# A hybrid attention and FFN kernel: where the operands of TensorE begin in SBUF

## The chip, the cores and the metric

The kernel runs on one core of one Trainium2 chip. What counts is the time of one execution on the device in microseconds; several executions are timed and their median is taken. The profile shows one more execution, recorded by the hardware profiler. Engines are called PE (TensorE's matmuls), PEld (its weight loads), DVE (VectorE), ACT (ScalarE), POOL (GpSimd) and SP (SyncE, which issues most DMAs).

## What is computed

The input x has 2048 tokens of 512 numbers. The tokens are normalised to xn. From xn come s, a gated recurrent attention with 16 value heads, and g, a mixture of experts in which the two experts with the highest summed router logits serve all tokens. The output is x + s * silu(ffn). All numbers are float32. Cut to what matters:

```python
def reference(x, W_qkv, W_z, W_b, W_a, conv_w, ..., W_out, gate_w, w1, b1, w2, b2):
    xn = layernorm(x)
    q, k, v = split(silu(causal_conv(xn @ W_qkv, conv_w)))     # 8 key heads, 16 value heads of 128
    z, beta = xn @ W_z, sigmoid(xn @ W_b)
    g = -exp(A_log) * softplus(xn @ W_a + dt_bias)
    q, k = l2norm(q) * 128 ** -0.5, l2norm(k)
    for t in tokens:                                           # per head, S is 128 x 128
        S = S * exp(g[t])
        S = S + outer(k[t], (v[t] - k[t] @ S) * beta[t])
        o[t] = q[t] @ S
    s = (rmsnorm(o) * norm_weight * silu(z)) @ W_out           # 2048 -> 512
    sel = top2(sum over tokens of xn @ gate_w.T)               # of 8 experts
    rw = softmax((xn @ gate_w.T)[:, sel])
    ffn = sum over k of rw[:, k] * (gelu(xn @ w1[sel[k]] + b1) @ w2[sel[k]] + b2)
    return x + s * silu(ffn)
```

## The kernel before

**Precision.** A large product is made of three matmuls in the type float32r. Each operand is kept as a high part and a low part (`..._hi`, `..._lo`), and `split3` (lines 316 to 319) adds high times high, low times high and high times low in PSUM:

```python
def split3(pe, ps, lh, ll, rh, rl, first, last):
    pe.matmul(ps, lh, rh, start=first, stop=False)         # L317
    pe.matmul(ps, lh, rl, start=False, stop=False)         # L318
    return pe.matmul(ps, ll, rh, start=False, stop=last)   # L319
```

The first operand of a matmul is loaded as weights (128 columns, 512 bytes of each partition), the second streams through the array (512 or 256 columns, 2048 or 1024 bytes). While one matmul streams, the weights of the next are loaded. A profile row names operands in alphabetical order and leaves buffer numbers out, so a row doesn't tell which operand is which; the text does.

**Stages.** Up to about 190 us the tokens are loaded, normalised and turned into `xn_hi` and `xn_lo` (partition = feature), which stay in SBUF until the FFN ends. Then attention runs in 32 blocks, a block being one key head with its two value heads over 512 tokens. The blocks are pipelined: in one step (some 34 us) `attention_step` of the TensorE program issues, in a fixed order written out by hand, the projections of k and q for block st + 1, v0 for block st, v1 and z for block st - 1 and the recurrence of block st - 2. The recurrence goes in chunks of 128 tokens: `chain_keys` (L532, L540), `chain_solve` (L549), `chain_state` (L558), `chain_out` (L568), with VectorE and ScalarE between them; projections stand between these to fill the time.

- `project` (line 378): 12 matmuls, weights `w_hi[kind]`, `w_lo[kind]`, 512 columns of `xn_hi`, `xn_lo` streaming. In a step there are 12 each for k, q, v0 and v1.
- `project_z` (line 417): the other way round. 128 columns of `xn_hi`, `xn_lo` are the weights, 256 columns of `w_hi["z"]`, `w_lo["z"]` stream. 12 matmuls for each of four chunks in a step.
- The inverse that `chain_solve` needs is made over two steps: `pair_matrices` (L452), VectorE's CP, `store_blocks` and `load_blocks` (DMAs through DRAM into A_in), GpSimd's `eliminate` (L1758, L1760), `store_inverse` and `load_inverse` (L1911, DMAs through DRAM into VT), VectorE's `diagonal` (L1400), and TensorE's `join_y32` (L495) and what follows. SP issues these DMAs in the order of its program, among the loads of E (`load_growth`, L1866) and decb (`load_decay`).

From about 1190 us the FFN runs in 16 parts (two experts, eight parts of 256 hidden columns), each over four blocks of 512 tokens. `up` (L317 to L319 on `ffn_w`, `xn`) makes the hidden rows: 24 matmuls a block, the w1 part as weights, the tokens streaming. `down` uses 128 columns of the hidden rows `h_hi`, `h_lo` as weights and streams 512 columns of the w2 part: again 24 a block. `up` runs one block ahead of `down`. The weights of part n stand in buffer set n % 2 (`fw_rows`, line 251): names `ffn_w1_hi0` ... `ffn_w2_lo0` and `ffn_w1_hi1` ... `ffn_w2_lo1`. They are loaded into `ffn_raw`, and ScalarE (L1087) and GpSimd (L1799) split them into the high and the low part. The last stage, from about 1930 us, multiplies the attention's output with W_out.

**Layout.** `alloc` (line 98) takes from SBUF in the order of the calls, on the left from low addresses and with `side="right"` from high ones; a closed stage (`p1.close()`) gives its place to the next. Every address is thus fixed by the order and the sizes. These are the addresses of the built program, for what TensorE reads:

```text
                       before              after
                       begins  mod 512     begins  mod 512
xn_hi                  196576      480     196576      480
xn_lo                  163808      480     163808      480
w_hi, w_lo of k, q      21984..    480      21984..    480
w_hi, w_lo of v0        34336..     32      30176..    480
w_hi, w_lo of v1        42528..     32      38368..    480
w_hi, w_lo of z         46624..     32      42464..    480
kqT                     67712      128      68064      480
CP                      84096      128      84448      480
VT                     112384      256     112608      480
k_rem, U, qd, S, R     142080..    256     142304..    480
ffn_w, set 0            26080..    480      26080..    480
ffn_w, set 1           144896..      0     144864..    480
h_hi, h_lo              46560..    480      46560..    480
wo_hi, wo_lo, ogT          ..      480         ..      480
cst (identity)          16512      128      16512      128
```

Inside these tiles every operand begins at a multiple of 512 bytes from the tile's start (VT's and CP's 32-row pieces excepted). Of the tiles that DMAs fill in attention, E goes from 38432 (32 mod 256) to 34272 (224), decb from 157440 (0) to 157664 (224), VT from 0 to 224 mod 256; CP, which is stored, goes from 128 to 224. `ffn_raw` and `w_raw` are at 224 mod 256 in both, A_in at 0.

Of the kernel before, what the change touches and what calls it, by code (L numbers as in the profile page):

```python
# [6 lines left out]
P = 128  # L7
T, D = 2048, 512
KEY_HEADS, HEADS, HD = 8, 16, 128
KW = 4  # L10
# [4 lines left out]
SB = 512  # L15
NSB = T // SB
CPS = SB // P
REP = HEADS // KEY_HEADS
NCH = CPS * REP
# [5 lines left out]
KQ_LIFE = 4  # L25
# [3 lines left out]
ORDER = ("k", "q", "v0", "v1")  # L29
# [49 lines left out]
softplus_steps router_steps stats var shift xn xn_lo beta softplus router rows_zero  # L79
conv_k conv_q conv_v0 conv_v1 nk nk_eps inv_n c_neg c_rem q_eps CP E V_diag S_zero R S ms og w_lo_kq  # L80
half_pow rstd sw_lo k_len qd factor product solve_step w_lo_vz
# [7 lines left out]
def build(nc, x, small_w, group_w, conv_w, dt_bias, a_log, norm_w, w_out, w1, b1, w2, b2, const, where, og_dram, out):  # L89
# [4 lines left out]
    top = ExitStack()  # L94
    with top:
        S_ = {n: top.enter_context(nc.semaphore(n)) for n in SEMAPHORES}

        def alloc(ctx, name, free, dtype=f32, side="left"):
            return ctx.enter_context(nc.sbuf_tensor(name, [P, *free], dtype, side=side))
# [17 lines left out]
        att = ExitStack()  # L117
        w_hi, w_lo, cvx = {}, {}, {}
# [2 lines left out]
            w_hi[k] = alloc(att, f"w_hi_{k}", [ND, P], f32r)  # L121
        for k in ("k", "q"):
            w_lo[k] = alloc(att, f"w_lo_{k}", [ND, P], f32r)
        for k in ("k", "q"):
            cvx[k] = alloc(att, f"cvx_{k}", [SB + KW - 1])
        w_hi["v0"], w_lo["v0"] = (alloc(att, f"w_{n}_v0", [ND, P], f32r) for n in ("hi", "lo"))
        E = alloc(att, "E", [CPS, REP * P])
        w_hi["v1"], w_lo["v1"] = (alloc(att, f"w_{n}_v1", [ND, P], f32r) for n in ("hi", "lo"))
        w_hi["z"], w_lo["z"] = (alloc(att, f"w_{n}_z", [ND, REP * HD], f32r) for n in ("hi", "lo"))
        for k in ("v0", "v1"):  # L130
            cvx[k] = alloc(att, f"cvx_{k}", [SB + KW - 1])
        vS = alloc(att, "vS", [REP, SB])
        neg_beta = alloc(att, "neg_beta", [NT, HEADS])
        decay = alloc(att, "decay", [NT, HEADS])
        remain = alloc(att, "remain", [NT, HEADS])
        total = alloc(att, "total", [NT, HEADS])
        taps = alloc(att, "taps", [4 * KEY_HEADS, KW])
        powers = alloc(att, "powers", [2 * CPS])
        half_pow, neg_half_pow = powers[:, 0:CPS], powers[:, CPS:2 * CPS]

        p2 = ExitStack()
        kqT = alloc(p2, "kqT", [KQ_LIFE, CPS, 2, P])
        CP = alloc(p2, "CP", [5, NCH, P])
        norms = alloc(p2, "norms", [4, 2 * CPS])
        inv_n = alloc(p2, "inv_n", [CPS])
        roots = alloc(p2, "roots", [4, 2 * CPS])
        c_neg = alloc(p2, "c_neg", [4, CPS, REP])
        c_rem = alloc(p2, "c_rem", [4, CPS, REP])
        q_sq = alloc(p2, "q_sq", [4, CPS])
        ms = alloc(p2, "ms", [2, 2 * REP])  # L150
# [30 lines left out]
        p2b = ExitStack()  # L181
        A_in = alloc(p2b, "A_in", [B32 * B32])
        V = alloc(p2b, "V", [2, VM, B32])
        prod = alloc(p2b, "prod", [VM, B32])
        VT = alloc(p2b, "VT", [2, NCH, P])
        V64 = alloc(p2b, "V64", [NCH, 2 * B32])
        Y32 = alloc(p2b, "Y32", [NCH, B32])
# [31 lines left out]
        wo_lo = [alloc(top, f"wo_lo{m}", [HEADS // WO, D], f32r) for m in range(WO // 2)]  # L219
        wo_raw = alloc(top, "wo_raw", [HEADS // WO, D])  # L220
        og_in = [alloc(top, "og_in0", [HEADS * HD])]
        nw = alloc(top, "nw", [1])
        fw.update({(n, h, 1): alloc(top, f"ffn_w{n}_{h}1", [ND * FW], f32r) for n in (1, 2) for h in ("hi", "lo")})
        th3 = alloc(top, "th3", [D])
        xn_life.close()

        p4 = ExitStack()
# [45 lines left out]
        def Cn(b, ch):  # L273
            return CP[:, b % 2, ch, :]

        def PT(b, ch):
            return CP[:, 2 + b % 3, ch, :]

        def CnPT(b, ch):
            lo, hi = b % 2, 2 + b % 3  # L280
            return CP[:, lo:hi + 1:hi - lo, ch, :]

# [40 lines left out]
        def tensor(pe):  # L323
# [116 lines left out]
            def pair_matrices(st, half):  # L440
# [5 lines left out]
                elif half == 0 and st == 0:  # L446
                    pe.wait_ge(S_["CP"], CPS)
                elif half == 1:
                    pe.wait_ge(S_["CP"], CPS * st + 2)
                for i in range(2):  # L450
# [48 lines left out]
            def join_z32(b):  # L499
                pe.wait_ge(S_["y32"], b + 1)  # L500
                for ch in range(NCH):
                    at = slice(NCH * B32 + ch * B32, NCH * B32 + (ch + 1) * B32)
                    pe.matmul(bank[LA][0:32, at], Y32[32:64, ch, :], VT[32:64, b % 2, ch, 32:64], start=True, stop=True)
                    pe.matmul(bank[LB][64:96, at], Y32[96:128, ch, :], VT[96:128, b % 2, ch, 96:128], start=True, stop=True)
                    r = pe.matmul(bank[LA][32:64, at], VT[32:64, b % 2, ch, 32:64], Y32[32:64, ch, :], start=True, stop=True)
                r.then_inc(S_["lev_z32"], 1)
# [7 lines left out]
            def join_z64(b):  # L514
                pe.wait_ge(S_["y64"], b + 1)
                for ch in range(NCH):
                    r = pe.matmul(bank[LB][0:64, ch * 64:(ch + 1) * 64], Y64[64:128, ch, :], VT[64:128, b % 2, ch, 64:128], start=True, stop=True)  # L517
                r.then_inc(S_["lev_z64"], 1)
# [24 lines left out]
            def chain_solve(b, i):  # L543
# [4 lines left out]
                for h in range(REP):  # L548
                    r = pe.matmul(bank[K_BANK][:, (REP + h) * HD:(REP + h + 1) * HD], VT[:, b % 2, REP * i + h, :], R[:, h, :], start=True, stop=True)  # L549
                r.then_inc(S_["solved"], 1)  # L550
# [247 lines left out]
        def scalar(act):  # L798
# [143 lines left out]
            def put_z32(b):  # L942
                act.wait_ge(S_["lev_z32"], b + 1)
                at = slice(NCH * B32, 2 * NCH * B32)
                act.copy(V64[32:64, :, 0:32], bank[LA][32:64, at].rearrange("p (c t) -> p c t", c=NCH))
                act.copy(VT[0:32, b % 2, :, 32:64], bank[LA][0:32, at].rearrange("p (c t) -> p c t", c=NCH))
                act.copy(VT[64:96, b % 2, :, 96:128], bank[LB][64:96, at].rearrange("p (c t) -> p c t", c=NCH)).then_inc(S_["z32"], 1)
# [1198 lines left out]
```

## Time and profile before

| | |
|---|---|
| runs timed | 2128.92, 2127.20, 2127.39 us; median 2127.39 |
| the profiled execution | 2126.86 us, span 2125.1 us |
| TensorE, mean granted clock over the span | 0.984 of 2.4 GHz |
| busy share of the span | PE 96%, PEld 82%, DVE 61%, ACT 43%, POOL 39% |
| DMA | 150.68 MB, mean 71 GB/s |

A group's busy time is the sum over its instructions. Matmuls are pipelined: a row's duration holds the pass through the array too and overlaps the next row, so the pace of a stream is the distance from start to start.

### The profile page before, as it was taken

The page shows a single profiled execution, that of the slowest core. Times are in us where ns is not written, and L with a number is a line of the kernel's source. Part 1 is how long each engine was busy: PE and PEld are TensorE (multiplying, and loading weights), DVE is VectorE, ACT ScalarE, POOL GpSimd, SP SyncE. Part 2 cuts the span into 40 slices and gives each one's busy share as a digit, 9 for nine tenths or more (in the row PEclk, how much of TensorE's full clock was granted, in tenths as well). Part 3 has the DMA queues.
Part 4 walks back from the last instruction along what each step waited for, and adds up shares of the span by engine and source line. Part 5 has one row for each costly group of instructions (what it writes and reads, how often), then busy time and mean ns, then how long its engine had stood idle before and what let it go on. Part 6 is the DMA issues. An engine that isn't in the chain of part 4 may idle for free.

```text
span 2125.1 us, 39639 instructions
## 1 busy us (share of the span) xinstructions
PE 2046.0 (96%) x13986; PEld 1737.0 (82%) x13986; DVE 1297.4 (61%) x3105; ACT 907.5 (43%) x2525; POOL 826.1 (39%) x2123
## 2 busy tenths in 40 slices
PE   5689999999999999999999999999999999999999
PEld 3578888888888888888888778888888888887887
DVE  6768887778778887878776354444444443364222
ACT  4456555455555565555655432222222322232111
POOL 2356666565666666666657210011001110010001
PEclk8889999999999999999999999999999999999999
DMA  4233544444535435343443220000000111022331
GB/s 130 40 74 76 96 87 99 74 97 81 90 90 94 93 81 98 81 103 81 98 78 86 70 80 20 21 31 21 30 20 21 40 31 49 0 89 91 119 119 60
DMA packets 219060, 150.68 MB, mean 71 GB/s; under 512 B 113264, under 2 KB 200176, under 8 KB 216816
## 3 DMA queue, kind: packets, MB, share of 16 engines
q1 hardware_dynamic: 185680, 144.15, 29.0%
q10 hardware_dynamic: 33184, 4.01, 1.2%
q8 instruction: 112, 1.84, 0.4%
q14 instruction: 84, 0.69, 0.1%
HBM read 118.48 MB, written 29.62 MB: 70 GB/s over the span
## 4 chain that ended last, share of the span: by engine, by line
PE 68%; issue 12%; DVE 6%; DMA 5%; POOL 4%; ACT 3%; SPq 2%; ACTq 0%; POOLq 0%; DVEq 0%
PE bank L317 17%; PE bank L319 16%; PE bank L318 16%; DMA VT<-v_dram 4%; PE bank L549 2%; PE bank L558 2%; PE bank L532 2%; PE bank L452 2%; PE bank L540 2%; PE bank L568 2%; PE bank L511 1%; POOL V L1760 1%; PE bank L517 1%; POOL prod L1758 1%; POOL y_out L1809 1%
## 5 line engine op out<-in xcount | busy, mean ns | idle before, releaser
L1758 POOL TENSOR_TENSOR prod<-A_in,V 128x60 f32<-128x60 f32 (+24 forms) x992 | 301.0, 303 | 273.3 <-DMA A_in<-a_dram 203.0
L1760 POOL TENSOR_TENSOR V<-V,prod 128x60 f32<-128x60 f32 (+24 forms) x992 | 310.9, 313 | 77.7
L1097 ACT ACTIVATE hid<-bank,bias 128x512 f32<-128x512 f32 x128 | 88.2, 689 | 458.0 <-PE bank L319 458.0
L1562 DVE TENSOR_TENSOR h_lo<-hid,h_hi 128x512 fp32r<-128x512 f32 x128 | 89.9, 704 | 314.3 <-ACT h_hi L1104 314.1
L1799 POOL TENSOR_TENSOR ffn_w_lo<-ffn_raw,ffn_w_hi 128x1024 fp32r<-128x1024 f32 x32 | 77.7, 2429 | 479.5 <-ACT ffn_w_hi L1087 479.5
L1576 DVE SCALAR_TENSOR_TENSOR gate_acc<-bank,rw,gate_acc 128x512 f32<-128x512 f32 x240 | 177.8, 748 | 63.0 <-PE bank L319 61.3
L317 PE MATMUL bank<-ffn_w_hi,h_hi 128*128 128x512 f32 x512 | 201.0, 393 | 2.7 <-DVE gate_acc L1571 1.6
L317 PE MATMUL bank<-xn_hi,ffn_w_hi 128*128 128x512 f32 x512 | 202.1, 395 | 0.0
L319 PE MATMUL bank<-xn_hi,ffn_w_lo 128*128 128x512 f32 x512 | 201.1, 393 | 0.0
L319 PE MATMUL bank<-ffn_w_hi,h_lo 128*128 128x512 f32 x512 | 200.9, 392 | 0.0
L318 PE MATMUL bank<-xn_lo,ffn_w_hi 128*128 128x512 f32 x512 | 200.9, 392 | 0.0
L318 PE MATMUL bank<-ffn_w_lo,h_hi 128*128 128x512 f32 x512 | 200.7, 392 | 0.0
L1442 DVE SCALAR_TENSOR_TENSOR S<-S,total,bank 128x128 f32<-128x128 f32 x256 | 77.1, 342 | 144.8 <-PE bank L558 144.7
L317 PE MATMUL bank<-w_hi_z,xn_hi 128*128 128x256 f32 x512 | 155.3, 303 | 6.1 <-DVE cvx_v L1343 4.8
L1343 DVE SCALAR_TENSOR_TENSOR cvx_v<-bank,taps,cvx_v 128x512 f32<-128x512 f32 x192 | 142.8, 744 | 10.8 <-ACT cvx_v L876 6.3
L318 PE MATMUL bank<-w_lo_z,xn_hi 128*128 128x256 f32 x512 | 144.9, 283 | 0.0
L319 PE MATMUL bank<-w_hi_z,xn_lo 128*128 128x256 f32 x512 | 144.9, 283 | 0.0
L317 PEld LDWEIGHTS bank<-ffn_w_hi,h_hi 128*128 128x128 f32 x512 | 96.1, 188 | 25.0 <-issue 3.5
L319 PEld LDWEIGHTS bank<-xn_hi,ffn_w_lo 128*128 128x128 f32 x512 | 96.1, 188 | 21.9
L319 PEld LDWEIGHTS bank<-ffn_w_hi,h_lo 128*128 128x128 f32 x512 | 96.1, 188 | 21.7
L318 PEld LDWEIGHTS bank<-ffn_w_lo,h_hi 128*128 128x128 f32 x512 | 96.0, 188 | 21.7
L318 PEld LDWEIGHTS bank<-xn_lo,ffn_w_hi 128*128 128x128 f32 x512 | 96.2, 188 | 21.4
(225 smaller groups left out, 5167.1 us busy)
## 6 DMA issues: line engine op xcount, KB each, us to landing
E<-eg_dram SPq DMA_DIRECT2D x64, 256.0 KB, 7.8
A_in<-a_dram SPq DMA_DIRECT2D x32, 512.0 KB, 4.0
decb<-dec_dram SPq DMA_DIRECT2D x128, 128.0 KB, 4.0
og_dram<-og SPq DMA_DIRECT2D x64, 256.0 KB, 2.1
ffn_raw<-w SPq DMA_DIRECT2D x32, 512.0 KB, 3.6
og_in<-og_dram SPq DMA_DIRECT2D x16, 1024.0 KB, 5.3
w_raw<-group_w SPq DMA_DIRECT2D x48, 256.0 KB, 7.6
x_in<-x SPq DMA_DIRECT2D x8, 512.0 KB, 6.4
```

Of the source, the lines that this page charges most:

```text
L317: pe.matmul(ps, lh, rh, start=first, stop=False)
L318: pe.matmul(ps, lh, rl, start=False, stop=False)
L319: return pe.matmul(ps, ll, rh, start=False, stop=last)
L452: r = pe.matmul(KQ_BANK[half][:, i * 2 * P:(i + 1) * 2 * P], kqT[:, b % KQ_LIFE, c, 0, :], kqT[:, b % KQ_LIFE, c, :, :].rearrange("p a t - ...
L1097: act.activation(hid[:, i % 2, :], bank[i % 4][:, :], ACT.Gelu_apprx_tanh, bias=bias1[:, k, f * NF + ft:f * NF + ft + 1]).then_inc(S_["gel ...
L1343: dve.scalar_tensor_tensor(cv[:, at], P_BANK[kind][:, :], taps[:, 4 * gr + n, j:j + 1], cv[:, at], MUL, ADD).then_inc(S_[f"conv_{kind}"], 1)
L1442: r = dve.scalar_tensor_tensor(S[:, h, :], S[:, h, :], total[:, cg, h0 + h:h0 + h + 1], bank[K_BANK][:, h * HD:(h + 1) * HD], MUL, ADD)
L1562: dve.tensor_tensor(h_lo[:, hb, ft, :], hid[:, i % 2, :], h_hi[:, hb, ft, :].bitcast(f32), SUB).then_inc(S_["h_lo"], 1)
L1576: dve.scalar_tensor_tensor(gate_acc[:, t, :], bank[4 + c][:, :], rw[:, k, t:t + 1], gate_acc[:, t, :], MUL, ADD).then_inc(S_["acc"], 1)
L1758: pool.tensor_tensor(prod[:, 0:m, 0:n], column, V[:, vb, 0:m, j:j + 1].to_broadcast([P, m, n]), MUL).then_inc(S_["product"], 1)
L1760: pool.tensor_tensor(V[:, vb, 0:m, j + 1:B32], V[:, vb, 0:m, j + 1:B32], prod[:, 0:m, 0:n], ADD).then_inc(S_["solve_step"], 1)
L1799: pool.tensor_tensor(fw[m, "lo", n % 2][:, :], raw[:, i % 2, :], fw[m, "hi", n % 2][:, :].bitcast(f32), SUB).then_inc(S_["ffn_lo"], 1)
```

## The change

Only allocations change, in their order and in one tile that nothing reads or writes (`gap`, 56 float32 or 224 bytes in each partition). The instructions of every engine, their order and their waits are the same in both; all line numbers behind the change move by one.

- `cvx` of k and q, whose tiles have 515 columns, move behind the z weights, so that the weights of v and z and E follow one another at remainder 480.
- `norms`, `roots` and `c_neg` (128 bytes each) move ahead of `vS`, and `kqT` and `CP` ahead of `powers`.
- `gap` stands ahead of `VT`, and moves it and all that follows in that stage.
- `nw` (one column) moves behind `th3`, so that set 1 of the FFN weights no longer begins behind it.

```diff
@@ -121,30 +121,28 @@
             w_hi[k] = alloc(att, f"w_hi_{k}", [ND, P], f32r)
         for k in ("k", "q"):
             w_lo[k] = alloc(att, f"w_lo_{k}", [ND, P], f32r)
-        for k in ("k", "q"):
-            cvx[k] = alloc(att, f"cvx_{k}", [SB + KW - 1])
         w_hi["v0"], w_lo["v0"] = (alloc(att, f"w_{n}_v0", [ND, P], f32r) for n in ("hi", "lo"))
         E = alloc(att, "E", [CPS, REP * P])
         w_hi["v1"], w_lo["v1"] = (alloc(att, f"w_{n}_v1", [ND, P], f32r) for n in ("hi", "lo"))
         w_hi["z"], w_lo["z"] = (alloc(att, f"w_{n}_z", [ND, REP * HD], f32r) for n in ("hi", "lo"))
-        for k in ("v0", "v1"):
+        for k in ORDER:
             cvx[k] = alloc(att, f"cvx_{k}", [SB + KW - 1])
+        norms = alloc(att, "norms", [4, 2 * CPS])
+        roots = alloc(att, "roots", [4, 2 * CPS])
+        c_neg = alloc(att, "c_neg", [4, CPS, REP])
         vS = alloc(att, "vS", [REP, SB])
...
         taps = alloc(att, "taps", [4 * KEY_HEADS, KW])
+        kqT = alloc(att, "kqT", [KQ_LIFE, CPS, 2, P])
+        CP = alloc(att, "CP", [5, NCH, P])
         powers = alloc(att, "powers", [2 * CPS])
         half_pow, neg_half_pow = powers[:, 0:CPS], powers[:, CPS:2 * CPS]
 
         p2 = ExitStack()
-        kqT = alloc(p2, "kqT", [KQ_LIFE, CPS, 2, P])
-        CP = alloc(p2, "CP", [5, NCH, P])
-        norms = alloc(p2, "norms", [4, 2 * CPS])
         inv_n = alloc(p2, "inv_n", [CPS])
-        roots = alloc(p2, "roots", [4, 2 * CPS])
-        c_neg = alloc(p2, "c_neg", [4, CPS, REP])
...
@@ -182,6 +180,7 @@
         prod = alloc(p2b, "prod", [VM, B32])
+        alloc(p2b, "gap", [56])
         VT = alloc(p2b, "VT", [2, NCH, P])
...
@@ -219,9 +218,9 @@
         og_in = [alloc(top, "og_in0", [HEADS * HD])]
-        nw = alloc(top, "nw", [1])
         fw.update({(n, h, 1): alloc(top, f"ffn_w{n}_{h}1", [ND * FW], f32r) for n in (1, 2) for h in ("hi", "lo")})
         th3 = alloc(top, "th3", [D])
+        nw = alloc(top, "nw", [1])
```

## Rows read from the trace of the kernel before

**Rows 1.** Windows of all engines: stretch, its length, busy us (instructions), granted clock, DMA.
```profile
500.00:700.00 200.00, 196.62 (x1774) 172.94 (x1774) 157.71 (x445) 111.28 (x375) 128.36 (x376) 0.99 0.49 88
1260.00:1900.00 640.00, 640.00 (x2781) 521.58 (x2780) 283.62 (x389) 186.01 (x267) 79.58 (x30) 1.00 0.09 27
```
**Rows 2.** Windows of TensorE, FFN parts 1 and 2 by first up matmuls.
```profile
1243.25:1287.88 44.63, 44.63 (x193) 1.00 0.08 24
1287.88:1331.65 43.77, 43.77 (x193) 1.00 0.08 24
```
**Rows 3.** Timeline (start, duration), FFN part 2: first down matmul, next up matmul.
```profile
1304.45 0.39 PE L317 MATMUL bank<-ffn_w_hi,h_hi 128*128 128x512 f32 x1
...
1309.89 0.39 PE L317 MATMUL bank<-xn_hi,ffn_w_hi 128*128 128x512 f32 x1
```
**Rows 4.** Timeline, FFN part 3: first matmul of a down block, next up matmul.
```profile
1348.30 0.40 PE L317 MATMUL bank<-ffn_w_hi,h_hi 128*128 128x512 f32 x1
...
1353.89 0.40 PE L317 MATMUL bank<-xn_hi,ffn_w_hi 128*128 128x512 f32 x1
```
**Rows 5.** Timeline, a projection of v: second and twelfth matmul.
```profile
578.02 0.40 PE L318 MATMUL bank<-xn_lo,w_hi_v 128*128 128x512 f32 x1
...
580.36 0.40 PE L319 MATMUL bank<-xn_hi,w_lo_v 128*128 128x512 f32 x1
```
**Rows 6.** Timeline, two projections of k: second and twelfth matmul of each.
```profile
563.60 0.39 PE L318 MATMUL bank<-xn_lo,w_hi_k 128*128 128x512 f32 x1
...
565.91 0.40 PE L319 MATMUL bank<-xn_hi,w_lo_k 128*128 128x512 f32 x1
...
631.20 0.40 PE L318 MATMUL bank<-xn_lo,w_hi_k 128*128 128x512 f32 x1
...
633.48 0.40 PE L319 MATMUL bank<-xn_hi,w_lo_k 128*128 128x512 f32 x1
```
**Rows 7.** Timeline, two projections of z: second and twelfth matmul of each.
```profile
566.98 0.28 PE L318 MATMUL bank<-w_lo_z,xn_hi 128*128 128x256 f32 x1
...
568.12 0.28 PE L319 MATMUL bank<-w_hi_z,xn_lo 128*128 128x256 f32 x1
...
573.84 0.28 PE L318 MATMUL bank<-w_lo_z,xn_hi 128*128 128x256 f32 x1
...
575.02 0.28 PE L319 MATMUL bank<-w_hi_z,xn_lo 128*128 128x256 f32 x1
```
**Rows 8.** Groups by line and shape: busy us, mean ns of one, idle before.
```profile
L318 PE MATMUL bank<-w_lo_z,xn_hi 128*128 128x256 f32 x512 | 144.9, 283 | 0.0
...
L318 PE MATMUL bank<-xn_lo,w_hi_v 128*128 128x512 f32 x256 | 102.2, 399 | 0.0
...
L568 PE MATMUL bank<-U,CP 128*128 128x128 f32 x512 | 78.5, 276 | 0.0
L540 PE MATMUL bank<-S,qd 128*128 128x128 f32 x512 | 78.2, 276 | 0.0
```
**Rows 9.** Line L1799: duration ns min/median/max, first and last start us.
```profile
L1799 POOL TENSOR_TENSOR ffn_w_lo<-ffn_raw,ffn_w_hi x32: 2350/2402/2918, 1178.5 to 1837.4; 128x1024 fp32r<-128x1024 f32 x32
```
**Rows 10.** Waits (us in total, times, longest), and from the tile VT its loads.
```profile
DVE V L1400 <- DMA VT<-v_dram: 15.3, 13, 3.1
PE bank L495 <- DVE V L1400: 7.2, 8, 2.7
DMA to landing us min/median/max: 1.7/7.7/11.4
```
**Rows 11.** DMA issues: count, KB each, median us from issue to landing.
```profile
E<-eg_dram SPq DMA_DIRECT2D x64, 256.0 KB, 7.8
A_in<-a_dram SPq DMA_DIRECT2D x32, 512.0 KB, 4.0
decb<-dec_dram SPq DMA_DIRECT2D x128, 128.0 KB, 4.0
ffn_raw<-w SPq DMA_DIRECT2D x32, 512.0 KB, 3.6
```

## The prediction

> **What bounds the kernel now.** I read the page's totals first, which the table above repeats: TensorE is busy 96% of a span of 2125.1 us. The profiled execution took 2126.86 us, 1.8 us more than its span and 0.53 us less than the median of the three runs (2127.39); the sum below is made against 2126.86. Then I asked for the engines' busy time by stretch. From 1260 to 1900 us, where the FFN runs, TensorE is busy 640.00 of 640.00 us, at the full clock; from 500 to 700 us, inside attention, it is busy 196.62 of 200 us, while VectorE has 157.71 and GpSimd 128.36 [rows 1]. So both stages are as long as TensorE's stream of matmuls, and the question is how far apart those matmuls start. Busy times don't tell that, since each matmul's time overlaps the next one's. The timeline tells it: starts are to be subtracted.
>
> The kernel before holds its own experiment. The FFN's weights alternate between two sets of buffers; set 0 begins at remainder 480 mod 512, where the tokens and the hidden rows begin too, and set 1 at remainder 0. Parts 0, 2, 4 ... use set 0, parts 1, 3, 5 ... set 1. The windows in rows 2 go from the first up matmul of one part to that of the next, 192 matmuls each (the view also counts one that reaches in): part 1 takes 44.63 us and part 2 43.77 [rows 2], and the later parts go on in turn. The timeline shows the same inside one down block of 24 matmuls: part 2, from 1304.45 to 1309.89 us, 5.44 us or 227 ns from start to start; part 3, from 1348.30 to 1353.89, 5.59 us or 233 ns [rows 3, 4]. Shapes, engine, clock and neighbours are the same; what differs is the buffer set.
>
> **The rule that speaks against it.** The Trainium skill ("TensorE: Matmul & The Clock Gate", section "Step-by-step: what each phase is for") says that the engine has two independent read ports, so that loading the next weights takes nothing from the matmul that is running; by it no remainder would matter and the time would stay at 2126.9 us. The trace disagrees: 233 against 227 ns [rows 3, 4].
>
> **FFN.** Eight parts use set 1, with 96 up and 96 down matmuls each: 8 x 192 = 1536. Up and down run one block apart, so a window of rows 2 that starts with a set-1 part holds 168 matmuls of set 1 and 24 of set 0, and the next one the reverse: 0.86 us for a net 144 matmuls, 6.0 ns each. From the down blocks it is (5.59 - 5.44)/24 = 6.2 ns. After the change both sets begin at 480, so I let all 1536 start 227 ns apart: **-9.2 us** (1536 x 6.0), at most -9.5 (x 6.2). Nothing stands ready to absorb it: TensorE had no idle time in 640 us, ScalarE was busy 186 and GpSimd 80 of them [rows 1].
>
> **Attention, projections of v.** The v weights move from remainder 32 to 480. Those of k are at 480 already, with the same shape and the same moving operand. From the second start of a v group to its twelfth, ten intervals, there are 2.34 us (578.02 to 580.36), 234 ns each [rows 5]. Two k groups of the same stretch give 2.31 us (563.60 to 565.91) and 2.28 us (631.20 to 633.48), 231 and 228 ns [rows 6]: the k groups begin unevenly and settle to 227 after a few matmuls, some late, some soon. So the gain is 3 to 6 ns for each of the 3 x 256 = 768 v matmuls [rows 8]: 2.3 to 4.6 us. I take 3.5 ns, since most k groups are of the slower sort: **-2.7 us**.
>
> **Attention, projections of z.** Here the tokens are loaded as weights and the z weights (32 before, 480 after) stream, 256 columns at a time. No row shows such a pair at equal remainders. But z itself has two speeds: ten intervals of 1.14 us (566.98 to 568.12), 114 ns, and of 1.18 us (573.84 to 575.02), 118 ns [rows 7]; most of the groups that I looked at are slow. 114 is half of 227, so I read it as the speed of an undisturbed stream. The gain is 0 to 4 ns for each of 1536 matmuls [rows 8], 0 to 6.1 us. A loss I leave out: no row shows a group of equal remainders that is slower than one of unequal. I take 2 ns, as half the groups settling, which is about what k does: **-3.1 us**.
>
> **The recurrence's small matmuls** read kqT, CP, VT, S, R, U, k_rem and qd, which go from 128 or 256 to 480. L540 reads qd and S, both at 256 before; L568 reads CP at 128 and U at 256. Both have a mean of 276 ns [rows 8], so equal remainders buy nothing there: 0.
>
> **Other engines.** They read and write the moved buffers too. I cost that at 0: GpSimd's splits of the FFN weights alternate between sets at 480 and at 0, and their minimum of 2350 ns lies close under their median of 2402 [rows 9], so neither remainder is much the quicker. If I am wrong, VectorE in attention, busy 79% [rows 1], is where it would show. `norms`, `roots`, `c_neg` and `nw` only change place; `gap` is read by nobody. No instruction is added, removed or moved past another, and no wait.
>
> **What becomes late next.** Attention's -5.8 us is not all kept. TensorE's join of the 32x32 inverses (L495) needs VectorE's transposes (L1400), and these the DMA into VT. Of 32 blocks VectorE found VT not yet landed in 13, for 15.3 us, and in 8 of them TensorE then waited, 7.2 us together, 2.7 at the longest [rows 10]. In those blocks TensorE arrives earlier and waits longer. The path to VT (pair products, CP, stores, GpSimd's elimination, loads) also starts from TensorE's work of more than a step earlier, so part of the gain comes through even there. I keep two thirds: **-3.9 us**.
>
> Sum: 2126.86 - 9.2 - 3.9 = 2113.8, and on the median 2114.3. **Forecast 2114.0 us.**
>
> **Rivals.**
> 1. Attention gives nothing: in every block the wait for VT takes the place of what the matmuls saved. For it: 13 of 32 blocks are at that edge [rows 10]. Against it: in the other 19 VT had landed when VectorE came. 2126.9 - 9.2 = 2117.7.
> 2. All of it is kept and z and v settle fully: 9.5 + 4.6 + 6.1 = 20.2, so 2106.7.
> 3. It isn't the remainder. Set 1 also lies elsewhere in the partition than set 0, and v elsewhere than k; if the region made the difference, or if loads and streams don't disturb each other at all, nothing moves: 2126.9. Against it: v at 34 to 46 KB lies close to k at 22 to 30 KB and is slow [rows 5, 6], so region explains two pairs only by coincidence.
> 4. Slower, by DMAs. VT's and CP's rows are 128 bytes for a DMA. They began at multiples of their own length and will begin 32 bytes short of one, so that each reaches into two such units. If that doubles what a row costs, VT's 1.7 us at its quickest [rows 10] becomes 3.4, and VT lands 1.7 us later in each block. The 13 blocks at the edge pay it in full, 22 us, and the FFN's 9.2 come off: 2139.8. It decides from 0.7 us a block (9.2/13). Against it: E, 32 bytes off a multiple of 128 in the kernel before, took 7.8 us for 256 KB, and decb, on one, 4.0 us for 128 KB; ffn_raw, which is 32 short already, took 3.6 us for 512 KB, and A_in, on one, 4.0 [rows 11]. So beginning off costs nothing visible with longer rows. The Trainium skill ("DMA: Bandwidth & Descriptors", section "How a descriptor splits into AXI transactions") gives the rule behind this rival: a transaction starts at a 256-byte boundary, and bytes fetched ahead of a descriptor's start cost time for nothing. Rows 11 do not bear it out as a limit here.
>
> That the change might not do what it says is no rival: the built program's addresses are those of the table above.
>
> **Numbers.** The forecast (FFN in full, attention in part) has 0.70, rival 1 0.15, rival 2 0.08, rival 3 0.04, rival 4 0.03. About 0.2% (4.3 us) is what a measurement of this kernel can tell from no change, so faster means below 2123.1: the first three, 0.93; same 0.04; slower 0.03. The range takes in the unknown parts of v, z and the wait: from rival 2 with 2 us more for a wait that may fall away (the longest at L495 is 2.7 us), 2105, to rival 1 with 3 us of later DMA, 2121.
>
> **What would show it.** Right: in the FFN all sixteen parts take 43.6 us between first up matmuls, with 227 ns between starts in every block; v groups read like k groups; the fast speed of z, 114 ns, becomes common; the small matmuls keep 276 to 284 ns. The waits at L495 and VectorE's for VT grow by a few us. Wrong: FFN parts still alternate between 44.6 and 43.8 (rival 3); FFN gains and attention is as long as before (rival 1); VT's median landing rises from 7.7 us to 9 or more, with waits at L495 of tens of us (rival 4).

## The result and the profile after

The changed kernel takes 2119.5 us (median of 9 runs, 2114.71 to 2124.61), the kernel before 2128.92 on the same chip (9 runs, 2121.09 to 2134.52). The ratio is 0.9956, with an interval of 0.9937 to 0.9974: faster by 0.26 to 0.63%. The profiled execution took 2118.6 us with a span of 2116.8, against 2126.86 and 2125.1. The forecast was 2114.0, the range 2105 to 2121. One execution of `att_only` below ran at a mean granted clock of 0.693 and took 3538.59 us; it is left out of that kernel's figures.

The windows of FFN parts 1 and 2 from first up matmul to first up matmul, after:

```profile
1245.12:1288.63 43.51, 43.51 (x194) 1.00 0.08 25
1288.63:1332.14 43.51, 43.51 (x194) 1.00 0.09 24
```

Part 1 fell from 44.63 to 43.51 us and part 2 from 43.77 to 43.51 [rows 2]: the alternation is gone. For fourteen of the sixteen parts (1 to 14), the same view with all engines gives the kernel before and then the changed one:

```profile
1243.25:1862.05 618.80, 618.80 (x2689) 504.54 (x2688) 270.20 (x371) 177.10 (x254) 77.36 (x30) 1.00 0.08 26
```

```profile
1245.12:1854.39 609.27, 609.27 (x2690) 504.66 (x2689) 270.24 (x371) 177.19 (x254) 77.11 (x30) 1.00 0.09 27
```

So 9.5 us come from these fourteen parts, and every engine but TensorE does the same work in the same busy time (VectorE 270.20 and 270.24, GpSimd 77.36 and 77.11). For all sixteen, the first and the last matmul of the FFN, before and then after:

```profile
1193.39 0.50 PE L317 MATMUL bank<-xn_hi,ffn_w_hi 128*128 128x512 f32 x1
...
1913.79 0.39 PE L319 MATMUL bank<-ffn_w_hi,h_lo 128*128 128x512 f32 x1
```

```profile
1195.33 0.50 PE L316 MATMUL bank<-xn_hi,ffn_w_hi 128*128 128x512 f32 x1
...
1904.87 0.39 PE L318 MATMUL bank<-ffn_w_hi,h_lo 128*128 128x512 f32 x1
```

From start to start that is 720.40 and 709.54 us: 10.9 us.

The FFN begins later than before, at 1195.33 instead of 1193.39 us. Attention and what stands ahead of it thus gave nothing in this execution; the FFN's 10.9 us are more than the whole gain of the span, 8.3. Why attention gave nothing shows in two timelines. A v group:

```profile
576.90 0.39 PE L317 MATMUL bank<-xn_lo,w_hi_v 128*128 128x512 f32 x1
...
579.19 0.39 PE L318 MATMUL bank<-xn_hi,w_lo_v 128*128 128x512 f32 x1
```

From its second start to its twelfth there are 2.29 us, 229 ns a matmul, where it was 234 [rows 5]. And a z group:

```profile
572.70 0.28 PE L317 MATMUL bank<-w_lo_z,xn_hi 128*128 128x256 f32 x1
...
573.90 0.28 PE L318 MATMUL bank<-w_hi_z,xn_lo 128*128 128x256 f32 x1
```

Ten intervals take 1.20 us, 120 ns each; before it was 118 in the slower and 114 in the quicker groups [rows 7]. Taken over all groups from 200 us on, from second start to last, v went from 233.3 to 230.2 ns on average (k stands at 229.3 after) and the median z group from 117.7 to 119.5; 14 of 116 z groups had 113.3 before, none has it after. That is -3.1 x 768 = -2.4 us and +1.8 x 1536 = +2.8 us, which cancel. **Equal remainders made z slower, not faster.**

The small matmuls stay where they were, as the groups by form show (mean ns of one behind the comma; rows 8 have 276 for both):

```profile
L567 PE MATMUL bank<-U,CP 128*128 128x128 f32 x512 | 78.5, 276 | 0.0
L539 PE MATMUL bank<-S,qd 128*128 128x128 f32 x512 | 78.2, 275 | 0.0
```

And the waits (us in total, times, longest) as well as the landing of VT's DMAs:

```profile
DVE V L1399 <- DMA VT<-v_dram: 15.4, 14, 3.7
PE bank L494 <- DVE V L1399: 8.3, 6, 3.4
```

```profile
DMA to landing us min/median/max: 1.8/7.7/10.9
```

Against 15.3 and 7.2 us, and 1.7/7.7/11.4 [rows 10]: the rows of VT, which now start 32 bytes short of a multiple of 128, land as they did.

### The profile page after: what moved, and what is told of

Its sections match the earlier page's. It is cut to its first block, busy times and chain, and to the rows that moved or that the text cites. A ratio compares the mean times of both kernels' runs of the same rounds, so it can differ in the third digit from the quotient of the medians.

```text
span 2116.8 us, 39639 instructions
## 1 busy us (share of the span) xinstructions
PE 2035.5 (96%) x13986; PEld 1741.4 (82%) x13986; DVE 1299.1 (61%) x3105; ACT 907.4 (43%) x2525; POOL 823.1 (39%) x2123
## 4 chain that ended last, share of the span: by engine, by line
PE 72%; issue 12%; DVE 6%; DMA 4%; ACT 3%; POOL 2%; SPq 1%; ACTq 0%; POOLq 0%; DVEq 0%
PE bank L316 17%; PE bank L317 17%; PE bank L318 17%; DMA VT<-v_dram 3%; PE bank L548 3%; PE bank L531 2%; PE bank L557 2%; PE bank L451 2%; PE bank L539 2%; PE bank L567 2%; PE bank L510 2%; PE bank L516 2%; POOL y_out L1808 1%; PE bank L485 1%; PE bank L494 1%
## 5 line engine op out<-in xcount | busy, mean ns | idle before, releaser
L316 PEld LDWEIGHTS bank<-xn_hi,ffn_w_hi 128*128 128x128 f32 x512 | 96.3, 188 | 19.6
```

## Experiments

The eight kernels go back to three questions: does the remainder alone make the difference, does each of the two parts of the change do what the sum of its matmuls says, and what is z's best place? Below, "offset" means where the streaming operand begins less where the weights begin, mod 256 (the first experiment shows why 256).

### The pairs by themselves

`pairs` leaves the reference's computation out: it runs only matmuls in float32r, 48 in a row for each of sixteen streaming tiles, all with the same four weight tiles, and writes zeros. The weights begin at 480 mod 512; `mov_a` too, and each next tile 32 bytes further on.

```diff
+        loads = alloc("loads", 4 * P, f32r)
+        for c in LETTERS:
+            moving[c] = alloc(f"mov_{c}", 4 * P + 8, f32r)
...
+            for cols in (512, 512, 256):
+                for c in LETTERS:
+                    for i in range(LONG):
+                        r = pair(c, cols, i == 0, i == LONG - 1)
+                    between()
```

> This program leaves out the whole computation and stores zeros: it only issues pairs of a weight load and a float32r matmul. The weights lie at remainder 480 mod 512; the streamed operand lies in 16 tiles, mov_a at 480, mov_b at 0, mov_c at 32 and so on to mov_p at 448. For each tile there are 48 pairs on end with 512 columns, and with 256, then six groups of 12 with two float32 matmuls between them. Theory A (the difference of the two remainders sets the pace): with 512 columns mov_a reads 227 ns from start to start and mov_b, mov_o and mov_p, the differences that the FFN's set 1 and v had, 233; with 256 columns mov_a reads 119 to 120, which is what z has now, and mov_c 118, which it had before. Theory B (where in the partition a tile lies): neighbours read alike, mov_a no quicker than mov_b, and no difference comes back in the kernel. If A holds, this run also says at which remainder z would run at its quicker pace of 113 ns.

The timeline writes each run of 48 as one row: its start and its length, which is 47 intervals and the last matmul's own time. 512 columns:

```profile
201.57 11.15 PE L58 MATMUL bank<-mov_a,loads 128*128 128x512 f32 x48
212.92 11.44 PE L58 MATMUL bank<-mov_b,loads 128*128 128x512 f32 x48
224.56 11.25 PE L58 MATMUL bank<-mov_c,loads 128*128 128x512 f32 x48
...
270.97 11.45 PE L58 MATMUL bank<-mov_g,loads 128*128 128x512 f32 x48
...
294.26 11.15 PE L58 MATMUL bank<-mov_i,loads 128*128 128x512 f32 x48
305.61 11.44 PE L58 MATMUL bank<-mov_j,loads 128*128 128x512 f32 x48
```

256 columns:

```profile
386.95 5.99 PE L58 MATMUL bank<-mov_a,loads 128*128 128x256 f32 x48
393.15 5.86 PE L58 MATMUL bank<-mov_b,loads 128*128 128x256 f32 x48
399.20 5.90 PE L58 MATMUL bank<-mov_c,loads 128*128 128x256 f32 x48
...
423.79 5.70 PE L58 MATMUL bank<-mov_g,loads 128*128 128x256 f32 x48
429.69 5.92 PE L58 MATMUL bank<-mov_h,loads 128*128 128x256 f32 x48
435.81 5.99 PE L58 MATMUL bank<-mov_i,loads 128*128 128x256 f32 x48
```

a to b is 0.29 us over 47 intervals, 6.2 ns, at 512 columns. From the second start to the last of each run the pace in ns is:

| offset mod 256 | tiles | 512 columns | 256 columns |
|---|---|---|---|
| 0 | a, i | 227.2 | 119.7 |
| 32 | b, j | 233.3 | 116.7 |
| 64 | c, k | 229.1 | 117.8 |
| 96 | d, l | 233.3 | 120.0 |
| 128 | e, m | 233.3 | 118.7 |
| 160 | f, n | 234.0 | 118.7 |
| 192 | g, o | 233.3 | 113.4 |
| 224 | h, p | 233.3 | 118.4 |

Three things follow. In such long rows of matmuls the remainder alone makes the difference: region, buffer and neighbours are out of it, since the two tiles of one row of the table lie 16640 bytes apart. The pattern comes again after 256 bytes (a and i, b and j), not after 512. And the best offset hangs on how long the stream is: 0 for 512 columns, 192 for 256 columns, where 0 is among the slowest.

The kernels agree with the table. In the kernel before, v streamed at offset 480 - 32, which is 192: 233.3 here, 233.3 there. z streamed at 32 - 480, which is 64: 117.8 here, 117.7 there. FFN set 1 had 224 in its up and 32 in its down matmuls, 233.3 both; set 0 had 0, 227.2. And after the change z is at 0: 119.7 here, 119.5 there. Something besides the offset counts where groups of twelve stand between other matmuls: k, at offset 0, reads 229.8 ns on average in the kernel before, not 227.2, and 14 of its 116 z groups read 113.3 at offset 64, where no tile of `pairs` does.

In every float32r run at least one of the two operands begins at 224 mod 256. That only the difference counts, wherever both lie, is therefore not shown.

### One half of the change at a time

`ffn_only` is the kernel before with `nw` moved behind `th3`, and nothing else; `att_only` is the changed kernel with `nw` put back.

```diff
-        nw = alloc(top, "nw", [1])
         fw.update({(n, h, 1): alloc(top, f"ffn_w{n}_{h}1", [ND * FW], f32r) for n in (1, 2) for h in ("hi", "lo")})
         th3 = alloc(top, "th3", [D])
+        nw = alloc(top, "nw", [1])
```

> The kernel before with nw moved behind th3 and nothing else: set 1 of the FFN weights begins 32 bytes lower, at remainder 480. Theory A: all FFN parts take 43.5 to 43.6 us, 9.8 us less in all than before, and attention is unchanged, so about 0.46% faster than before. Theory B (set 1 is slow for where it lies): 32 bytes don't matter, parts 1, 3, 5 ... still take 44.6 us, ratio 1.000.

> The changed kernel with nw put back: the FFN as before, attention as changed. Theory A (v gains what z loses): the v groups read 230 ns, the z groups 119 to 120, a step has 34.05 us as in the changed kernel, and the ratio to the kernel before is 0.999 to 1.001. Rival (attention's loss lies in waits, for VT or E, whose rows no longer begin at multiples of 128 bytes): the waits for VT and E are longer than before in this run too, by several us, and the ratio is 1.002 or more.

| | us (runs) | ratio to before, interval | v, ns | z, ns |
|---|---|---|---|---|
| ffn_only | 2117.43 (12) | 0.9958, 0.9941 to 0.9974 | 233.3 | 117.8 |
| att_only | 2131.08 (11) | 1.0013, 0.9997 to 1.0028 | 229.9 | 119.5 |

Both ran on one chip, where the kernel before took 2128.78. The place of `nw`, which holds four bytes in a partition and shifts set 1 by 32, is worth the whole of the change. The first up matmuls of parts 1, 2 and 3 of `ffn_only`:

```profile
1242.85 0.39 PE L317 MATMUL bank<-xn_hi,ffn_w_hi 128*128 128x512 f32 x1
...
1286.37 0.39 PE L317 MATMUL bank<-xn_hi,ffn_w_hi 128*128 128x512 f32 x1
...
1329.88 0.39 PE L317 MATMUL bank<-xn_hi,ffn_w_hi 128*128 128x512 f32 x1
```

Both parts take 43.5 us, though set 1 lies only 32 bytes from where it lay, so theory B is out. The other half of the change, everything but `nw`, is worth nothing or a little less, and its FFN alternates as ever; the windows of its parts 1 and 2:

```profile
1249.37:1294.00 44.63, 44.63 (x193) 1.00 0.08 24
1294.00:1337.77 43.77, 43.77 (x194) 1.00 0.08 24
```

Its ratio, 1.0013, lies between the two forecasts (up to 1.001 and from 1.002), and its interval takes in both. Did the waits for VT take what v saved? Its waits speak against it:

```profile
DVE V L1399 <- DMA VT<-v_dram: 16.1, 12, 3.1
PE bank L494 <- DVE V L1399: 9.6, 8, 2.7
```

TensorE waits 9.6 us in 8 blocks, before 7.2 in 8 [rows 10]. 2.4 us more is less than the forecast's gain of 5.8, and less than two profiled executions of the changed kernel differ by (8.3 and, in `changed_again`, 4.8). VectorE's wait for E is 16.3 us, before 14.6. The paces already sum to +0.4 (-2.4 for v, +2.8 for z), so there was next to nothing for a wait to take. The times bear that sum out when the granted clock is allowed for: the span of each execution times its mean granted clock, averaged, is 2090.9 us for the kernel before (29 executions) and 2091.5 for `att_only`, a difference of +0.5 with a standard error of 0.7. (This is an estimate, as if all of the span went with the clock.)

### z at other places

`z_at_32` puts two of the four `cvx` tiles ahead of the z weights again, so that v keeps the offset 0 and z has the 64 that it had before. `z_at_160` puts `c_neg` there as well, 128 bytes, and z streams at 160 - 480, which is 192: the fast row of the table.

```diff
+        for k in ("k", "q"):
+            cvx[k] = alloc(att, f"cvx_{k}", [SB + KW - 1])
+        c_neg = alloc(att, "c_neg", [4, CPS, REP])
         w_hi["z"], w_lo["z"] = (alloc(att, f"w_{n}_z", [ND, REP * HD], f32r) for n in ("hi", "lo"))
-        for k in ORDER:
+        for k in ("v0", "v1"):
             cvx[k] = alloc(att, f"cvx_{k}", [SB + KW - 1])
...
-        c_neg = alloc(att, "c_neg", [4, CPS, REP])
```

(`z_at_32` is the same without the two `c_neg` lines.)

> The changed kernel with cvx of k and q put ahead of the z weights, so that these begin at remainder 32 as before the change; every other operand of TensorE stays where the change put it. Theory A: the z groups return to 118 ns with some at 113, 1.5 to 2 ns less for each of 1536 matmuls, 2.5 to 3 us; v stays at 230; the time is 0.12% below that of the changed kernel. Rival (z lost for another reason, such as the work of the other engines beside it): z stays at 119 to 120.

> The changed kernel with cvx of k and q and c_neg ahead of the z weights, which then begin at remainder 160, 192 past the tokens' remainder mod 256, where the pairs program read 113.3 ns (its tiles mov_g and mov_o). Theory A: most z groups read 113 to 116 ns where the changed kernel has 119 to 120, some 4 ns for each of 1536 matmuls, 6 us of TensorE's time, of which two thirds come through: 4 us below the changed kernel, 0.2%. Rival 1 (the pace in the kernel is not that of the pairs program, since other groups precede it): z stays above 117. Rival 2 (the wait for VT takes all of it): z reads 114 and the time is that of the changed kernel.

`z_at_32`: 2116.19 us (12 runs), ratio 0.9953, interval 0.9935 to 0.9972; its z is back at 117.8, with 22 of 117 groups at 113.3. It ran beside `ffn_only`, and the two intervals overlap, so by the time alone v's 2.4 us aren't shown. Nor is the expected 0.12% on the changed kernel: 0.9953 stands against 0.9956 and, run again, 0.9964. `z_at_160`: 2112.1 us (6 runs) beside 2124.76 of the kernel before, ratio 0.9934, interval 0.9914 to 0.9954. A z group of it:

```profile
572.15 0.28 PE L319 MATMUL bank<-w_lo_z,xn_hi 128*128 128x256 f32 x1
...
573.29 0.28 PE L320 MATMUL bank<-w_hi_z,xn_lo 128*128 128x256 f32 x1
```

1.14 us for ten intervals, 114 ns. But only 52 of 117 groups read below 114, and 15 more below 116; 48 others stand at about 117.8, and the median is 114.9. In `pairs`, groups of twelve behind other matmuls at this offset also alternated, between 114 to 115 and 117.8. What decides between the two is not settled. Against the changed kernel, run again on the same chip (2117.13 us in 7 runs, below), this is 5.0 us less; the intervals of the two ratios (0.9914 to 0.9954 and 0.9947 to 0.9981) overlap a little. Span times granted clock averages 2075.2 us here and 2080.0 there, with standard errors of 0.5 and 0.7: by the same estimate the 5 us are real.

### 256 or 512

`off_256` moves z and FFN set 1 to 224 mod 512, which is 256 bytes off the 480 of the tokens. If 512 were the period, both should be disturbed there; if it is 256, nothing changes.

```diff
-        w_hi["z"], w_lo["z"] = (alloc(att, f"w_{n}_z", [ND, REP * HD], f32r) for n in ("hi", "lo"))
         for k in ORDER:
             cvx[k] = alloc(att, f"cvx_{k}", [SB + KW - 1])
+        c_neg = alloc(att, "c_neg", [4, CPS, REP])
+        w_hi["z"], w_lo["z"] = (alloc(att, f"w_{n}_z", [ND, REP * HD], f32r) for n in ("hi", "lo"))
...
-        c_neg = alloc(att, "c_neg", [4, CPS, REP])
...
+        alloc(top, "gap1", [64])
         fw.update({(n, h, 1): alloc(top, f"ffn_w{n}_{h}1", [ND * FW], f32r) for n in (1, 2) for h in ("hi", "lo")})
```

> The changed kernel with the z weights and set 1 of the FFN weights 256 bytes higher, at remainder 224; the tokens, the hidden rows and set 0 stay at 480. Theory A as the pairs program has it (the pattern repeats after 256 bytes, as mov_a and mov_i read the same): every FFN part takes 43.5 us, z reads 119 to 120, the time is that of the changed kernel. Rival (512 bytes is the period, as the change's own words have it): parts 1, 3, 5 ... take 44.6 us again, the FFN loses 9 us, and z reads something else.

> The changed kernel once more, beside the others on one chip: 0.9956 of the kernel before, within 0.002, and z at 119 to 120 ns.

`off_256` takes 2119.3 us (10 runs, ratio 0.9969, interval 0.9957 to 0.9981) and the changed kernel on the same chip 2117.13 (7 runs, 0.9964, 0.9947 to 0.9981): no difference. z stands at 119.5 in both, and parts 1 and 2 of `off_256` take the same 43.51 us:

```profile
1245.12:1288.63 43.51, 43.51 (x194) 1.00 0.07 25
1288.63:1332.14 43.51, 43.51 (x194) 1.00 0.08 24
```

Equal remainders mod 512, which the change made, are enough, but the period is 256.

### What is disturbed?

`narrow` leaves the computation out as `pairs` does. It asks whether the load of the weights is what disturbs the stream: with 64 or 32 weight columns a load has less to read. And it asks whether float32 shows the effect too, for the recurrence's sake.

```diff
+            for width in (128, 64, 32):
+                for c in "ab":
+                    for i in range(LONG):
+                        narrow(c, width, i)
+                    between()
+            for cols in (256, 128):
+                for c in "abg":
+                    for i in range(LONG):
+                        full(c, cols, i)
+                    between()
```

> This program leaves out the whole computation and stores zeros. It issues 48 pairs of a weight load and a matmul on end: 512 float32r columns with 128, 64 and 32 weight columns for mov_a (equal remainders) and mov_b (32 further), then float32 (not float32r) with 256 and 128 columns for mov_a, mov_b and mov_g. Theory A with the cost in the time that a load and a stream overlap: mov_b loses 6.6 ns on mov_a with 128 weight columns, about half of that with 64 and a quarter with 32; in float32 the stream reads half as fast, and no tile differs, as in the recurrence's matmuls. Rival (a fixed cost for each start at another remainder, whatever is loaded): mov_b loses 6.6 ns at every width.

The six runs with 512 columns of float32r, with 128, 64 and 32 weight columns:

```profile
26.16 11.04 PE L66 MATMUL bank<-mov_a,loads 128*128 128x512 f32 x48
...
37.40 11.44 PE L66 MATMUL bank<-mov_b,loads 128*128 128x512 f32 x48
...
49.05 11.30 PE L66 MATMUL bank<-mov_a,loads 128*64 128x512 f32 x48
...
60.55 11.32 PE L66 MATMUL bank<-mov_b,loads 128*64 128x512 f32 x48
...
72.07 11.35 PE L66 MATMUL bank<-mov_a,loads 128*32 128x512 f32 x48
...
83.62 11.43 PE L66 MATMUL bank<-mov_b,loads 128*32 128x512 f32 x48
```

From second start to last: with 128 weight columns 226.7 ns at offset 0 (a) and 233.3 at offset 32 (b); with 64 columns 230.4 and 230.9; with 32 columns 231.4 and 233.0. The difference goes from 6.6 to 0.5 and 1.6 ns, but not because b got quicker in proportion: a got slower by 3.7 and 4.7. (The first of these runs follows others on a without a break; in `pairs` a reads 227.2.) The rival, the same 6.6 ns at every width, is out. But a load that reads less and disturbs less would leave a alone. So the simple picture, loads that take turns with the stream, doesn't hold as it stands, and the mechanism stays open. In float32 the offset did nothing at the three places tried; the rows of the timeline for 256 columns at offsets 0, 32 and 192:

```profile
95.33 20.89 PE L70 MATMUL bank<-mov_a,loads 128*128 128x256 f32 x96
...
116.49 20.89 PE L70 MATMUL bank<-mov_b,loads 128*128 128x256 f32 x96
...
137.66 20.89 PE L70 MATMUL bank<-mov_g,loads 128*128 128x256 f32 x96
```

Each of the 48 matmuls shows as two records here, 215.8 ns apart; all three runs last 20.89 us.

## Why the prediction was right, and where it was not

**FFN, -9.2 us, at most -9.5.** Right in its cause, and too small. What the kernel before showed between its two buffer sets was the whole cause, and there was nothing to absorb the gain: 10.9 us from the first matmul to the last, with `ffn_only` at -11.4 on the medians. The reading of 6.0 ns took parts 1 and 2 as differing in a net 144 matmuls and nothing else. But the old part 2 was not as quick as set 0 can be: it held a down block on set 1, and the up blocks on either side of that took 5.48 us (the first from 1287.89 to 1293.37) where a block takes 5.44 after the change. So parts take 43.5 us, not 43.6.

**v, -2.7 us.** Right: -3.1 ns x 768 = -2.4, which brings v (230.2) near k (229.3).

**z, -3.1 us, between 0 and 6.1.** This step failed, sign and all: it is +2.8. The prediction read the quicker of z's two speeds, 114 ns, as the speed of an undisturbed stream "half of 227", and took equal remainders to give it. It wrote "A loss I leave out: no row shows a group of equal remainders that is slower than one of unequal". The rows showed that for 512 columns only; no row of the kernel before held a stream of 256 at offset 0. There the offset 0 is 119.7, one of the slowest, and 113.4 belongs to 192. A bound of the same 4 ns on the other side would have put z's term at 0 and, with two thirds of v's 2.7 kept, the forecast at about 2116 (2126.9 - 9.2 - 1.8).

**"Attention's -5.8 us is not all kept", two thirds through the waits for VT.** The total it gave, -3.9, should have been near 0, and for another reason than that of the first rival, which came nearest in the total (2117.7 against 2119.5). The waits barely moved (7.2 to 8.3 us, 15.3 to 15.4); there was next to no gain for them to eat. That rival's number was right and its mechanism was not. By the prediction's own signs, "FFN gains and attention is as long as before" came out, and the fast speed of z did not become common.

**The small matmuls, 0.** Right: 276 and 275 ns. `narrow` shows no effect of the offset in float32, the type of these, with 256 or 128 columns.

**DMAs, other engines, 0.** Right to within what shows in the time. VT's median landing is 7.7 us in both, and VectorE's and GpSimd's busy times over FFN parts 1 to 14 are the same; VectorE's three costliest groups of attention keep their means (744, 473 and 700 ns). One thing did move: SP's stores of CP take 1.8 us in the median instead of 1.6, also in `att_only`, while `ffn_only` has 1.6. The Trainium skill ("DMA: Bandwidth & Descriptors", section "How a descriptor splits into AXI transactions") has bytes fetched ahead of a descriptor's start cost beats. The stores, which read rows of CP, moved the way of that rule; that it is the cause is not shown. The loads of VT did not move.

**"It isn't the remainder."** Out: `pairs` holds everything else fixed, and `ffn_only` moves set 1 by 32 bytes. The Trainium skill ("TensorE: Matmul & The Clock Gate", section "Step-by-step: what each phase is for") has two independent read ports, by which, as the prediction read it, the place of the operands would not matter. At 226.7 against 233.3 ns the measurement decides against that consequence for float32r; whether the ports are what is disturbed stays open.

**The total** lay in the range partly by luck. The forecast took 13.1 us off the kernel before (9.2 + 3.9); the medians differ by 9.4. The FFN gave 10.9 in the profiled executions, 1.7 more than forecast, so that all the rest lost some 1.5 where 3.9 were to be gained. The two misses, of opposite sign, cancelled in part. Of the loss, v and z explain 0.4; for the rest no cause is shown, and it is less than single executions of one kernel differ by. Of the 5.5 us between 2114.0 and 2119.5 these misses make 3.7; another 1.5 is that the kernel before took 2128.92 beside the changed one, not 2127.39.

## What to carry to other kernels

When a kernel has the same matmul with operands from two buffer sets, subtract starts in both: a few per cent between them, at the same shape and clock, can be a layout effect, as here, where moving one small tile removed it. Work the offset out as streaming operand less weights, mod 256, for each shape, measure that shape by itself before moving anything, and don't carry the best value from one length of stream to another. Here the version with offset 0 for 512 columns and 192 for 256 columns (`z_at_160`) beats both kernels: 2112.1 us beside 2124.76.

## What was not expected of the hardware

- Matmuls in float32r have a pace that hangs on the offset of their two operands in SBUF: 227.2 to 234.0 ns for 512 columns, 113.4 to 120.0 for 256. In float32 it didn't at offsets 0, 32 and 192 (215.8 ns a record with 256 columns).
- Fewer weight columns don't make the stream quicker: at offset 0, 226.7 ns for 128 columns, 230.4 for 64, 231.4 for 32.
- A short wait can cost more than itself. In the changed kernel's profiled execution TensorE waited 3.36 us for VectorE at 538 us, then ran 10.2 us at half the clock (1.2 instead of 2.4 GHz), by estimate another 5.1 us:

```profile
541.68 0.26 PE L494 MATMUL bank<-V,CP 32*32 32x32 f32 x1 [3.36 <-DVE V L1399]
```

```profile
541.30:551.50 10.20, 9.82 (x112) 8.63 (x113) 6.25 (x16) 3.98 (x13) 3.80 (x10) 0.50 0.17 43
```

In the kernel before the wait in that block was 2.7 us [rows 10], and the same stretch, the wait included, was granted 0.83. Such stretches come in different blocks in different kernels, and they go with the time of single executions: of 29 of the kernel before on one chip the quickest, 2121.18 us, had a mean granted clock of 0.987, the slowest, 2136.91, one of 0.981. The difference of 0.006 is by estimate 13 of those 15.7 us.
